# Local attention: the softmax division moved from the weights to the outputs, with the outputs turned in the next step

## The edit

Before, the exponentials are multiplied by the reciprocal of their row sum (two multiplies of 128 x 512 per tile), turned, and multiplied with the values as the stationary side, so that the result comes out as channels by queries and is copied once for the output projection. After, the exponentials are turned and multiplied as they are, with the turned weights as the stationary side and the values moving, so that the result is queries by channels. VectorE multiplies it by the reciprocals on the way out of PSUM (one multiply of 128 x 512, at the end of its step), TensorE turns it in four transposes in the next step behind the projections, and ScalarE copies it there, ahead of the exponentials of head half 0 rather than at the end of the step. Besides, the two semaphores for the stores of each batch's query and key parts, early in the kernel, become one that counts both.

```diff
@@ semaphores; splitting and storing the parts, waits for them (three places like the last) @@
-        parts_stored = [[sem(f"parts_stored{b}_{w}") for w in "qk"] for b in range(B)]
+        parts_stored = [sem(f"parts_stored{b}") for b in range(B)]
...
-                eng.wait_ge(parts_stored[b - 2][w], 16)
+                eng.wait_ge(parts_stored[b - 2], 32)
...
-            for one in parts_stored[0]:
-                sp.wait_ge(one, 16)
+            sp.wait_ge(parts_stored[0], 32)
...
@@ ScalarE, step @@
+                    if late:
+                        act.wait_ge(onT_done, m)
+                        wait(act, wo_done, m - 1)
+                        act.activation(oT[:].rearrange("p c t -> p (c t)"), PS[:, 7, :], ACT.Copy).then_inc(oTs_ready, 1)
                     if output:
                         act.wait_ge(max_ready, 2 * m + 2)
                         exps(0, u)
...
                         wait(act, pT_done, j - 1)
+                        wait(act, on_ready, j - 1)
                         exps(1, 1 - u)
-                    if output:
-                        act.wait_ge(pv_done, m + 1)
-                        wait(act, wo_done, m)
-                        act.activation(oT[:].rearrange("p c t -> p (c t)"), PS[:, 7, :], ACT.Copy).then_inc(oTs_ready, 1)
@@ TensorE, step: behind the three projections @@
+                    if late:
+                        pe.wait_ge(on_ready, m)
+                        for c in range(PAIRS):
+                            mm = pe.transpose(PS[:, 7, c * P:(c + 1) * P], on[:, c * P:(c + 1) * P], ident[:])
+                        mm.then_inc(onT_done, 1)
                     if scores:
                         pe.wait_ge(q_scaled, j + 1)
...
                     if output:
-                        pe.wait_ge(pn_ready, 2 * m + 2)
+                        pe.wait_ge(wexp_done, H2 * m + H2)
...
-                        for c in range(PAIRS):
+                        for h in range(H2):
                             for x, of in enumerate((veven, vodd)):
-                                for k in range(2):
-                                    h = 2 * c + k
-                                    at = c * P + WINDOW * x
-                                    mm = pe.matmul(PS[64 * k:64 * k + 64, 7, at:at + WINDOW], of[:, v, h * DH:(h + 1) * DH],
-                                                   pT[:, k, c, WINDOW * x:WINDOW * (x + 1)], start=True, stop=True)
+                                rows = slice(WINDOW * x, WINDOW * (x + 1))
+                                mm = pe.matmul(PS[rows, 7, h * DH:(h + 1) * DH], pT[:, h % 2, h // 2, rows],
+                                               of[:, v, h * DH:(h + 1) * DH], start=True, stop=True)
                         mm.then_inc(pv_done, 1)
@@ VectorE, step @@
-                    def norm(k):
-
-
-                        dve.wait_ge(wexp_done, H2 * m + PAIRS * (2 - k))
-                        ch.link(dve.reciprocal(rrec[:, u, k, :], rsum[:, u, k, :]))
-                        p = pbuf[:, u, k, :, :]
-                        dve.tensor_tensor(p, p, rrec[:, u, k, :].unsqueeze(2).broadcast_to([P, PAIRS, P]), ALU.mult)\
-                           .then_inc(pn_ready, 1)
-
-                    if output:
-                        norm(1)
+                    def outputs():
+                        dve.wait_ge(pv_done, m + 1)
+                        wait(dve, onT_done, m)
+                        ch.link(dve.reciprocal(rrec[:, u, :, :].rearrange("p k c -> p (k c)"),
+                                               rsum[:, u, :, :].rearrange("p k c -> p (k c)")))
+                        dve.tensor_tensor(on[:].rearrange("p (c k d) -> p c k d", c=PAIRS, k=2),
+                                          PS[:, 7, :].rearrange("p (c k d) -> p c k d", c=PAIRS, k=2),
+                                          rrec[:, u, :, :].rearrange("p k c -> p c k").unsqueeze(3)
+                                          .broadcast_to([P, PAIRS, 2, DH]), ALU.mult).then_inc(on_ready, 1)
+
                     if proj:
                         squares()
-                    if output:
-                        norm(0)
-                    if proj:
                         parts()
...
                     if scores:
                         maxima(0)
+                    if output:
+                        outputs()
```

More of the change, by code:

```diff
@@ L275, in network_kernel @@
         pT = sb("pT", [P, 2, PAIRS, P], at=la)
+        on = sb("on", [P, INNER], at=la)
         oT = sb("oT", [P, PAIRS, P], at=la)
@@ L315, in network_kernel @@
             sems("qk_summed q_scaled k_scaled qkT_done qkT_kept v_kept sc_done max_ready wexp_done")
-        (pn_ready, pT_done, pT_kept, pv_done, oTs_ready, wo_done, xw_ready) = \
-            sems("pn_ready pT_done pT_kept pv_done oTs_ready wo_done xw_ready")
+        (pT_done, pT_kept, pv_done, on_ready, onT_done, oTs_ready, wo_done, xw_ready) = \
+            sems("pT_done pT_kept pv_done on_ready onT_done oTs_ready wo_done xw_ready")
         (moved_done, n_ready, fg_done, fa_done, gelu_done, fgate_done, ff_done, ff_added) = \
@@ L335, in store_parts @@
             eng.dma_start(parts_dram[w, :, b * P:(b + 1) * P, :].rearrange("s r t -> r s t"),
-                          parts[:, b % 2, w, :, :]).then_inc(parts_stored[b][w], 16)
+                          parts[:, b % 2, w, :, :]).then_inc(parts_stored[b], 16)
         def split_parts(eng, b, w, rest, done, n):
@@ L533, in _ @@
             for stored in parts_stored[1:]:
-                for one in stored:
-                    sp.wait_ge(one, 16)
+                sp.wait_ge(stored, 32)
             sp.wait_ge(zeros_ready, 1)
@@ L817, in _ @@
             for stored in parts_stored:
-                for one in stored:
-                    act.wait_ge(one, 16)
+                act.wait_ge(stored, 32)
             exps(0, 0, 0)
@@ L1802, in step @@
                         maxima(0)
-                tile_steps(dve, step, ch, 2)
+                    if output:
+                        outputs()
+                tile_steps(dve, step, ch, 1)
                 dve.wait_ge(xw_ready, (l + 1) * NT)
```

## The computation

```python
DIM, DEPTH, HEADS, DIM_HEAD, WINDOW = 128, 2, 8, 64, 64

def local_attention(q, k, v):              # windows of 64 queries, 128 keys each
    ...
    sim = jnp.einsum('bhwid,bhwjd->bhwij', bq, bk)
    ...
    sim = jnp.where(mask, -jnp.finfo(sim.dtype).max, sim)
    attn = jax.nn.softmax(sim, axis=-1)
    out = jnp.einsum('bhwij,bhwjd->bhwid', attn, bv)
    return out.reshape(b, h, n, d)

def _layer(x, wqkv, qs, ksc, wo, lg, lb, w1, b1, w2, b2):
    h = shift_token(x)
    qkv = h @ wqkv
    q, k, v = jnp.split(qkv, 3, axis=-1)
    ...
    q = l2norm(q) * qs
    k = l2norm(k) * ksc
    q, k = rotary_xpos(q, k)
    o = local_attention(q, k, v)
    o = o.transpose(0, 2, 1, 3).reshape(b, n, INNER)
    x = x + o @ wo
    ...                                    # then the gated feed-forward
```

## The kernel as it stood

| | before |
|---|---|
| time, median of 3 runs | 2371.67 us (2369.04 to 2372.07) |
| profiled execution: its time | 2368.42 us |
| its span | 2366.6 us |
| PE (TensorE matmul) busy | 1897.5 us, 80% |
| DVE (VectorE) busy | 1585.4 us, 67% |
| ACT (ScalarE) busy | 1262.5 us, 53% |
| POOL (GpSimd) busy | 841.1 us, 36% |
| mean granted TensorE clock | 0.898 |

### Profiler output for the unedited kernel

One profiled execution on the slowest core, in us unless ns is written; L12 is line 12 of the kernel. 1 busy time (PEld: TensorE's weight loads), 2 busy tenths in 40 slices (PEclk: granted clock), 3 DMA queues, 4 the chain that ended last, 5 costly groups with the idle time before them and its releaser, 6 DMA issues.

```text
span 2366.6 us, 43939 instructions
## 1 busy us (share of the span) xinstructions
PE 1897.5 (80%) x13280; PEld 1017.5 (43%) x13280; DVE 1585.4 (67%) x3350; ACT 1262.5 (53%) x3158; POOL 841.1 (36%) x698
## 2 busy tenths in 40 slices
PE   4999899799899998618862765799997969998794
PEld 2122222222222222518761543466665636666562
DVE  4978688688688871414433556788884648888566
ACT  2067577567566777216542332577773357777521
POOL 9300000000000000650007532798992138989512
PEclk7599899899899999659995787899998979999897
DMA  4432222223132202211111002111110001111000
GB/s 114 129 56 52 45 44 44 45 44 71 40 58 52 44 24 77 75 51 52 52 52 32 26 10 83 25 28 29 29 27 10 0 14 28 27 31 27 19 0 36
DMA packets 103784, 100.76 MB, mean 43 GB/s; under 512 B 15568, under 2 KB 76752, under 8 KB 103184
## 3 DMA queue, kind: packets, MB, share of 16 engines
q1 hardware_dynamic: 97120, 85.57, 15.7%
q0 software_dynamic: 4096, 8.40, 1.2%
q10 hardware_dynamic: 2400, 4.72, 0.6%
HBM read 43.07 MB, written 38.67 MB: 35 GB/s over the span
## 4 chain that ended last, share of the span: by engine, by line
PE 45%; POOL 15%; DVE 14%; issue 12%; ACT 7%; SPq 5%; DMA 1%; DVEq 1%; POOLq 0%; ACTq 0%
PE PS L1114 10%; PE PS L1083 9%; PE PS L1101 8%; POOL rqk L750 4%; DVE mx L1450 3%; POOL qkr L756 3%; PE PS L1411 3%; SPq L574 3%; POOL xbuf L685 3%; POOL qkr L762 2%; ACT pbuf L979 2%; PE PS L1419 2%; PE PS L1283 2%; PE PS L1346 2%; PE PS L1360 1%
## 5 line engine op out<-in xcount | busy, mean ns | idle before, releaser
L812 ACT ACTIVATE probs<-PS 128x512 f32<-128x512 f32 x1024 | 534.4, 602 | 327.1 <-PE PS L1101 300.9
L1450 DVE TENSOR_REDUCE mx<-PS 128x1 f32<-128x512 f32 x1024 | 634.5, 683 | 97.4 <-PE PS L1083 97.3
L1083 PE MATMUL PS<-kst,qst 96*128 96x512 bf16 x1024 | 416.6, 409 | 59.2 <-DVE mx L1450 33.9
L1101 PE MATMUL PS<-qst,kst 99*128 99x512 bf16 x1024 | 388.8, 388 | 5.7 <-ACT probs L812 5.7
L673 POOL TENSOR_SCALAR rstd<-mv 128x4 f32<-128x4 f32 x8 | 1.8, 226 | 856.5 <-DVE mv L391 856.2
L1114 PE MATMUL PS<-probs,vaug 128*32 128x512 f32 x2048 | 276.0, 612 | 0.1
L1083 PEld LDWEIGHTS PS<-kst,qst 96*128 96x128 bf16 x1024 | 101.3, 99 | 396.9 <-DVE mx L1450 296.9
L979 ACT ACTIVATE pbuf<-PS,nb 128x128 f32<-128x128 f32 x512 | 183.5, 388 | 66.2 <-DVE nb L1773 66.2
L750 POOL TENSOR_TENSOR rqk<-rin,neghalf 128x16 f32<-128x16 f32 x64 | 208.1, 3252 | 5.4
L1323 PE MATMUL PS<-wl,hs 128*128 128x512 f32 x384 | 188.3, 628 | 9.2 <-DVE prod L1761 5.0
L762 POOL TENSOR_TENSOR qkr<-qkr,rqk 128x512 f32<-128x512 f32 x128 | 156.1, 1240 | 11.4 <-POOL qkr L756 11.4
(11 more groups left out here) (236 smaller groups left out, 3282.3 us busy)
## 6 DMA issues: line engine op xcount, KB each, us to landing
xbuf<-zeros SPq DMA_DIRECT2D x32, 640.0 KB, 4.2
veven<-vodd SPq DMA_DIRECT2D x129, 128.0 KB, 2.3
qst<-parts_dram SPq DMA_DIRECT2D x144, 64.0 KB
kst<-parts_dram SPq DMA_DIRECT2D x144, 64.0 KB
parts_dram<-parts ACTq DMA_DIRECT2D x6, 768.0 KB, 17.7
xt<-xbuf SPq DMA_DIRECT2D x72, 64.0 KB, 1.8
xbuf<-yb SPq DMA_DIRECT2D x72, 64.0 KB, 1.6
wpk<-in_moe_w SPq DMA_DIRECT2D x16, 256.0 KB, 5.1
```

The costliest lines, as they stand in the source:

```text
L812: act.activation(probs[:, kt % 2, i // 2, i % 2 * 512:i % 2 * 512 + 512], PS[:, score_bank(u, kt, i), :], ACT.Exp).then_inc(exp_done, 1)
L1083: pe.matmul(PS[:, bank, :], qst[0:ZROWS, u, h, qt * P:(qt + 1) * P], kst[0:ZROWS, u, h, half * 512:half * 512 + 512], start=True, stop=True)\
L1101: pe.matmul(PS[:, score_bank(u, kt, i), :], kst[0:SROWS, u, h, kt * P:(kt + 1) * P], qst[0:SROWS, u, h, 512 * half:512 * half + 512], star ...
L1450: dve.tensor_reduce(mx[:, i // 2, i % 2:i % 2 + 1], PS[:, bank, :], AX.X, ALU.max)\
```

## Expected

The prediction took the slowest loop through TensorE, ScalarE, VectorE and GpSimd to bound each tile step; 0.74 to 1.03 us more over some 62 steps, 46 to 64 us, taken as 50, gave 2422 us, range 2396 to 2442.

## Timing with the edit

The edit cost 1.4% of the run time.

| | before, same chip | changed |
|---|---|---|
| time, median of 4 runs each | 2370.36 us (2363.79 to 2372.07) | 2403.02 us (2401.05 to 2405.02) |
| ratio to before | | 1.0143, 95% interval 1.0121 to 1.0165 |
| span of the profiled execution | 2366.6 us | 2402.4 us |
| PE, DVE, ACT, POOL busy, us | 1897.5, 1585.4, 1262.5, 841.1 | 1907.5, 1500.8, 1268.8, 792.1 |

The kernel is slower by 32.7 us. The work of VectorE and GpSimd shrank by 84.6 and 49.0 us and that of TensorE grew by only 10.0 us, so busy time is not the explanation.

What follows compares the result with a forecast made beforehand.

Steps and rivals of the forecast that it cites:

- The direction: Attention tile loops: the kernel gets slower, with a chance of 0.83 for slower by over 0.2%.
- the cost of a step: Each full step of the two layers' tile loops was to grow by 0.74 to 1.03 us.
- the number of steps that pay it: Some 62 full steps of the 64 in the two tile loops, for 46 to 64 us, taken as 50.
- the delay of the exponentials: On ScalarE, the even heads' exponentials start at 1705.26, 1.29 us later, behind the output copy and its new transposes.
- the slack in front of the copy of queries and keys: Waiting ahead of ScalarE's copy of turned queries and keys: 0.26 us in the step read, 0.55 us on average.
- The lower end: Smallest growth of a tile-loop step: 1.29 us later exponentials less 0.55 us average slack, 0.74 us.
- The upper end: Largest growth of a tile-loop step: ScalarE's copy of turned queries and keys starts 1.03 us later than 1705.78.
- the other side: Tile loops stay bound by GpSimd, whose 0.51 us square-sum wait vanishes: up to 33 us back, about 2340 us; faster 0.11.
- The merged semaphores: One semaphore for the early query and key stores was to change the time by zero.

## Review

### Why the prediction was right, and what of its sum was off

**The main cause.** The change made ScalarE wait. Its program copies the turned outputs ahead of the exponentials of one half of the heads, and the copy needs four transposes that stand on TensorE behind the three projections. ScalarE stands idle for 0.70 us in every step, and the exponentials, the copy of queries and keys, the weight transposes, scores, values and next projections all queue behind it in a loop of 10.00 us where a step had taken 9.33 us. The proof is the changed kernel with that one copy moved behind the exponentials: 2361.25 us rather than 2403.02 us, 42 us less, with every transpose kept and a step of 9.17 us on average. With the transposes left out instead it was 2354.67 us, with the same step; both stages took 717 us, and the 6.6 us between the two medians lie outside them and were not explained.

**The direction was forecast by this mechanism**: the output copy, put ahead of the exponentials, would have to wait for the new transposes and push the copy of queries and keys and everything behind it. The trace shows each part: the transposes start 2.68 us after the projections, just where the query transposes had stood, they take 0.60 us, and the output copy starts at 3.32 us (predicted 3.28 us, 1704.65 against 1701.37). The time, 2403.02 us, lies inside the range of 2396 to 2442 us but 19 us below the 2422 us that was given.

**The mis-sized terms** are the cost of a step and the number of steps that pay it. The prediction took 50 us, which is 0.81 us in each of 62 steps; the stage of the two attention loops grew by 33.8 us, which makes 16.2 of the 19 us. The kernel before, 1.3 us faster than at the time of the prediction, is another part.

The cost of a step was the delay of the exponentials, 1.29 us, less the slack in front of the copy of queries and keys, 0.26 to 0.55 us: 0.74 to 1.03 us. Over the last 27 steps of the second layer, the steady ones, the exponentials start 3.83 us after the projections where they started at 2.58 us, so 1.25 us later. From there to the copy of queries and keys it is 1.37 us where it was 1.93 us, so the slack was 0.56 us. The copy starts 0.68 us later, and the step grew by 10.00 - 9.33 = 0.67 us. The lower end was nearly right, but the agreement of 0.55 with 0.56 us is in part luck: the 4.4 us of waiting were divided by the 8 waits, not by the some 10.7 steps in those 100 us, which would give 0.41 us.

The upper end, 1.03 us, added whole durations: 0.61 us for the output copy, and 1.55 us from the first exponential to the end of the last readout of a row sum. But the records of neighbouring ScalarE instructions overlap. After the copy at 1708.63 the first exponential starts at 1709.12, 0.49 us on, and the copy of queries and keys starts 1.37 us after that. 0.49 + 1.37 = 1.86 us against 0.61 + 1.55 = 2.16 us: 0.30 us too much, against 0.04 us by which the output copy started later than predicted. In the step that the prediction had read, the shift is therefore 0.77 us. The Trainium skill, "ScalarE: Activation LUTs", section "What ACT_TABLE_LOAD costs", says that back-to-back activations overlap by about 93 ns; the trace agrees, with 0.11 us between the copy's end at 1709.23 and the exponential's start at 1709.12.

**Not all steps grew.** 62 steps at 0.67 us would be 41.5 us, and the stage grew by 33.8 us. The other 7.7 us lie in the first three steps of each layer. The first two, in which the pipeline fills, took 7.02 and 10.10 us in the first layer before and 7.11 and 10.09 us after, and much the same in the second: 0.2 us more in all four, where 2.7 us were due. The third step of each layer took 11.97 and 11.92 us in the kernel before and 9.94 us in the changed one: 4.0 us less in all, where 1.3 us more were due.

Most of those 4.0 us go with TensorE's granted clock. In the first layer it was at 0.63 and 0.80 of full speed (of its levels of 1.2 and 2.4 GHz, so partly at the lower) between 1509 and 1515 us in the kernel before, after 1.31 us of matmuls in the 3 us from 1506, and at full speed in the same place of the changed kernel, after 1.53 us of matmuls in 3 us. In the second layer it was at 0.72 between 1942 and 1948 us before and again at full speed after. On the chain of waits the weight transposes, the mask and the scores took 1.94 + 0.85 + 1.38 = 4.17 us there in the first layer before and 1.06 + 0.43 + 1.03 = 2.52 us after, 1.65 us of the 2.03 us. The prediction had no such term, and nothing in its mechanism leads there. These are the first layer's windows (start:end, length, busy us of PE, PEld, DVE, ACT, POOL, then PE clock, DMA share, GB/s), first before, then after:

```profile
1506.00:1509.00 3.00, 1.31 (x8) 0.83 (x8) 2.97 (x5) 2.07 (x10) 2.57 (x3) 1.00 0.26 57
1509.00:1512.00 3.00, 2.16 (x9) 1.85 (x10) 2.49 (x6) 0.88 (x2) 2.92 (x2) 0.63 0.00 0
1512.00:1515.00 3.00, 3.00 (x67) 2.20 (x65) 0.96 (x2) 1.28 (x3) 2.74 (x3) 0.80 0.02 5
```
```profile
1508.00:1511.00 3.00, 1.53 (x9) 0.84 (x8) 2.25 (x4) 2.51 (x11) 2.60 (x4) 1.00 0.38 83
1511.00:1515.00 4.00, 3.23 (x68) 2.65 (x70) 2.12 (x6) 1.85 (x3) 3.92 (x2) 1.00 0.00 0
```

Why the clock fell in one kernel and not in the other, no run tested.

**The gain that the other side rested on is real, but not by the route given, and it went into slack.** The case for a faster kernel was that GpSimd would no longer wait for the square sums once no normalisation stood ahead of them, worth up to 33 us. The kernel before with that work left out was indeed 27.7 us faster. Yet GpSimd's wait for the square sums grew there, from 0.43 to 0.87 us per step over the steady part of the second layer. What shrank was GpSimd's own work, from 841.1 to 792.7 us, 0.76 us per step, as its instructions no longer ran beside VectorE's weight multiplies. Less work and more waiting leave 0.32 us, of the 0.40 us by which the step became shorter. Such a sum says where on GpSimd the time went, not what caused it: how much of the 27.7 us comes from the lighter GpSimd and how much from the multiplies being off VectorE's queue, no run separated. In the changed kernel GpSimd waits 1.94 us per step, because the loop through ScalarE ends last.

The accounts, each from two measured times (beside these kernels the one before took 2369.52 us): the normalisation taken away gives 27.7 us (2369.52 to 2341.83 us); its replacement by an output multiply, the values in the new form, the copy early and the merged semaphores cost 12.8 us (to 2354.67 us); the transposes in front of that copy cost 48.4 us (to 2403.02 us). The early copy alone made 5.5 us in the kernel before, with the normalisation still there; how the 12.8 us divide was not measured.

**The merged semaphores** were put at zero. The stage starts at 1485.9, 1487.8 and 1487.9 us in the three kernels with separate semaphores and at 1488.2, 1488.6 and 1489.7 us in the three with merged ones, one profiled execution of each: 1.6 us later on average, where the three of a group lie 2.0 and 1.5 us apart. Whether they cost anything is open; it would be some 2 us in front of the loops and nothing of the 33.8 us inside them.

### What to carry to other kernels

Work that moves off one engine and onto the end of another's queue is not priced by its duration but by what its consumer, in program order, now waits for: place a copy that needs a late product behind the work that needs nothing of it. In a ring of engines, write down the new loop start to start, from instruction start to next instruction start; records overlap on ScalarE, and a sum of whole durations came out 0.30 us too long in one step of 10 us. Divide a sum of waits by the steps of the stretch, not by the waits. And compare the two halves of a change by leaving each out: here a gain of 28 us was buried under costs of 61 us, and moving one block of four lines takes back 42 us.

### What the runs showed of the hardware

A VectorE multiply with two inputs in SBUF and GpSimd's elementwise instructions delay one another. In the kernel before, the weight multiply took 691 ns at best and 897 ns on average, up to 1578 ns, and one of the two in a step stood beside GpSimd's scaling. That scaling took 1240 ns on average in the kernel before and 1043 ns with the normalisation left out, and GpSimd's power (the step that makes the inverse norms), beside which the other multiply stood, 3252 and 2926 ns. The changed kernel's multiply reads one input from PSUM and never took more than 692 ns, also beside the scaling, which is at 1042 ns there. The lines of the two multiplies in the query by source line (ns: least, median, most), of the kernel before and then of the changed one:

```profile
L1782 DVE TENSOR_TENSOR pbuf<-pbuf,rrec x128: 691/693/1578, 1505.6 to 2232.6; 128x512 f32<-128x512 f32 x128
```
```profile
L1783 DVE TENSOR_TENSOR on<-PS,rrec x64: 691/691/692, 1516.4 to 2272.6; 128x512 f32<-128x512 f32 x64
```

The Trainium skill, "SBUF — State Buffer", section "SBUF: two separate sides", says that a VectorE instruction with two SBUF inputs contends for a shared port pair with a GpSimd instruction that reads SBUF, and that whichever comes second is blocked for the whole of the other. The times agree with a contention of just these operations; that a blocked instruction waits for the whole of the other is not shown by them.

The order of start mattered in these runs. In the kernel before, the power starts just behind the second multiply of a step (1705.90 against 1705.77 us) and takes 3332 ns in the median. With the output copy early, in the kernel before, it starts ahead of that multiply (1709.44 against 1709.75 us), and takes 2923 to 2927 ns in all 64 steps, while the multiply beside it takes its 0.69 us.

Whether the values or the turned weights are the stationary side of the value product made no difference here: 1.08 us from the first of its 32 matmuls to the next projections in both kernels (1709.41 to 1710.49 us before, 1704.23 to 1705.31 us after).
